# W2 read in pieces of 512 bytes, channel order restored in the PSUM write

### What is the reference?

```python
inner = relu(einsum('bnesd,esdf->bnesf', permuted, W1) + b1)
result_permuted = einsum('bnesf,esdf->bnesd', inner, W2) + b2    # W2: 32 x 4 x 512 x 32, fp32, 8.4 MB
result = einsum('bnesd,bntes->bntd', result_permuted, perm)
x = x + tanh(g_ffn[0]) * result
```

### What was edited?

The split of the channel index in a quarter goes from (half t, y, e) to (y, t, e): partition y holds the four neighbouring channels 4y to 4y+3 where it held two pairs from the two halves. A contiguous piece in memory so becomes 4 x 32 x 4 = 512 bytes where it was 256. The two loads of a quarter are now the two halves of the experts (c) where they were the two halves of the channels. The transposes write `w2T` in the order (t, y, e) as before, which now is not the order of the channels; each matmul reads `w2T` contiguously and writes its 128 columns to PSUM by a pattern: for each t, 32 pairs of numbers, 16 bytes from one pair to the next.

```diff
-    w2_v = a["L0_ffn_W2"].rearrange("g s (q t y e) f -> s q t y g (e f)", q=4, t=2, e=2)
+    w2_v = a["L0_ffn_W2"].rearrange("g s (q y t e) f -> s q y g (t e f)", q=4, t=2, e=2)
...
-        w2_raw = answers[:, :, :, :, :].rearrange("p h d n e -> p (h d n e)").rearrange("p (q t g e f) -> p q t g e f", q=4, t=2, g=NG, e=2)
+        w2_raw = answers[:, :, :, :, :].rearrange("p h d n e -> p (h d n e)").rearrange("p (q g t e f) -> p q g t e f", q=4, t=2, g=NG, e=2)
...
-                def load_w2(q, t):
+                def load_w2(q, c):
+                    gs = slice(c * KG, (c + 1) * KG)
                     for s in range(S):
-                        sp.dma_start(w2_raw[s * 32:(s + 1) * 32, q, t, :, :, :].rearrange("y g e f -> y g (e f)"),
-                                     w2_v[s, q, t]).then_inc(w2_in[2 * q + t], 16)
+                        sp.dma_start(w2_raw[s * 32:(s + 1) * 32, q, gs, :, :, :].rearrange("y g t e f -> y g (t e f)"),
+                                     w2_v[s, q, :, gs, :]).then_inc(w2_in[2 * q + c], 16)
...
                 def turn_w2(q):
-                    for t in range(2):
-                        dve.wait_ge(w2_in[2 * q + t], 64)
+                    for c in range(CB):
+                        dve.wait_ge(w2_in[2 * q + c], 64)
+                        gs = slice(c * KG, (c + 1) * KG)
+                        to = w2T[:, gs, q * QW:(q + 1) * QW].rearrange("p g (t y e) -> p g t y e", t=2, e=2)
                         for e in range(2):
-                            at = q * QW + t * QP + e
-                            ins = dve.transpose(w2T[:, :, at:at + QP - 1:2], w2_raw[:, q, t, :, e, :])
+                            ins = dve.transpose(to[:, :, :, :, e], w2_raw[:, q, gs, :, e, :])
                         ins.then_inc(w2_turned, 1)
...
-                                    mm = pe.matmul(ps[64 * c:64 * c + 64, (n + i) % RING, x * QW:(x + 1) * QW],
+                                    out = ps[64 * c:64 * c + 64, (n + i) % RING, x * QW:(x + 1) * QW]
+                                    mm = pe.matmul(out.rearrange("p (y t e) -> p t y e", t=2, e=2),
                                                    wide[par][at, g, :, :].rearrange("p e n -> p (e n)"),
-                                                   w2T[at, g, q * QW:(q + 1) * QW], start=True, stop=True)
+                                                   w2T[at, g, q * QW:(q + 1) * QW].rearrange("p (t y e) -> p t y e", t=2, e=2),
+                                                   start=True, stop=True)
```

### Where does the old version spend its time?

The page is one execution under the profiler, slowest core; times in us unless marked ns, Lnnn a source line. Parts: engine busy times, 40 slices in busy tenths (PEclk is TensorE's granted clock), DMA queues, the critical chain, the costliest instruction groups (busy, mean ns, idle before and its releaser), DMA issues. The chain is left out here.

```text
span 1855.0 us, 46434 instructions
## 1 busy us (share of the span) xinstructions
PE 1726.7 (93%) x18368; PEld 1526.9 (82%) x18368; DVE 1157.9 (62%) x2096; ACT 725.1 (39%) x1459; POOL 484.2 (26%) x546
## 2 busy tenths in 40 slices
PE   8999999999999999999999999999748997399898
PEld 6898999998999998999998999998636776366665
DVE  4566667666666666666666666666423443487576
ACT  3343344343344343344343344343213443255454
POOL 0224223224223224322224322223033330021120
PEclk9999999999999999999999999999868999599999
DMA  6122232222232222232222232221195223965554
GB/s 197 55 74 79 87 104 95 73 73 78 86 104 95 73 73 78 85 103 96 73 73 78 86 103 96 73 73 36 34 288 150 69 69 77 176 163 149 144 158 141
DMA packets 190768, 186.44 MB, mean 101 GB/s; under 512 B 76320, under 2 KB 154656, under 8 KB 186528
## 3 DMA queue, kind: packets, MB, share of 16 engines
q1 hardware_dynamic: 190656, 184.74, 33.5%
HBM read 135.16 MB, written 49.55 MB: 100 GB/s over the span
## 5 line engine op out<-in xcount | busy, mean ns | idle before, releaser
L480 POOL TENSOR_TENSOR ctxL<-ctx_raw,ctxH 125x512 fp32r<-125x512 f32 x192 | 253.5, 1355 | 36.6 <-ACT ctxH L568 36.6
L728 PE MATMUL ps<-probsTL,ctxH 125*128 125x224 f32 x768 | 216.3, 282 | 0.0
L496 ACT ACTIVATE probs<-ps,exp_shift 128x750 f32<-128x750 f32 x64 | 56.7, 886 | 403.8 <-DVE exp_shift L601 403.8
L730 PE MATMUL ps<-probsTH,ctxH 125*128 125x224 f32 x768 | 210.7, 274 | 0.0
L729 PE MATMUL ps<-probsTH,ctxL 125*128 125x224 f32 x768 | 210.1, 274 | 0.0
L473 POOL TENSOR_TENSOR x<-x,out_bias_row 128x512 f32<-128x512 f32 x64 | 81.1, 1289 | 450.9 <-DMA x<-in_x 442.9
L1400 PE MATMUL ps_down<-w2T,hidden_wide 64*64 64x128 f32 x3584 | 125.4, 289 | 59.4 <-DVE w2T L1333 37.1
L1400 PEld LDWEIGHTS ps_down<-w2T,hidden_wide 64*64 64x64 f32 x3584 | 108.8, 143 | 83.5 <-issue 80.8
L728 PE MATMUL ps<-ctxTL,atH 128*96 128x376 f32 (+1 forms) x512 | 172.6, 337 | 0.9 <-DVE x L638 0.9
L729 PE MATMUL ps<-ctxTH,atL 128*96 128x376 f32 (+1 forms) x512 | 171.1, 334 | 0.0
L730 PE MATMUL ps<-ctxTH,atH 128*96 128x376 f32 (+1 forms) x512 | 170.8, 334 | 0.0
(11 more groups left out here) (141 smaller groups left out, 4090.2 us busy)
## 6 DMA issues: line engine op xcount, KB each, us to landing
ctx_raw<-in_ctx SPq DMA_DIRECT2D x32, 1500.0 KB
x_pairs<-x_scratch SPq DMA_DIRECT2D x56, 256.0 KB, 3.7
out<-x_pairs SPq DMA_DIRECT2D x56, 256.0 KB, 2.4
tok<-halves_scratch SPq DMA_DIRECT2D x3, 3584.0 KB, 29.1
xn<-in_x SPq DMA_DIRECT2D x32, 256.0 KB, 3.1
x<-in_x SPq DMA_DIRECT2D x32, 256.0 KB, 4.3
x_scratch<-x SPq DMA_DIRECT2D x32, 256.0 KB, 2.0
halves_scratch<-token_halves SPq DMA_DIRECT2D x32, 256.0 KB, 2.9
```

Of the source, the lines that this page charges most:

```text
L480: pool.tensor_tensor(ctxL[:, c, :], ctx_raw[1 - par][:, c, :], ctxH[:, c, :].bitcast(F32), ALU.subtract).then_inc(ctx_low, 1)
L496: act.activation(probs[0:n, q, :].rearrange("p (a b) -> p a b", b=KH), score_view(q), ACT.Exp, bias=shift[0:n, q, 1:2], scale=SCALE, accum ...
L728: pe.matmul(out, lh, rl, start=first, stop=False)
L730: return pe.matmul(out, lh, rh, start=False, stop=last)
```

### How long did it take before?

| | |
|---|---|
| median of three runs | 1854.55 us |
| profiled execution, its own time | 1856.86 us |
| its span | 1855.0 us |
| PE busy in the span | 1726.7 us (93%) |
| line 1400, matmuls of the second product | 3,584, 125.4 us busy |
| line 1314, ScalarE out of PSUM | 224, 121.4 us busy |
| line 1352, VectorE turns answers | 28, 127.5 us busy |
| chain that ended last, line 1400 | 4% of the span |
| chain that ended last, line 1429 | 3% of the span |
| chain that ended last, line 1214 (W2 issues) | 1% of the span |

### What was predicted before the run?

At the start of the down stage the kernel waits for W2; 6.1 us (quarters 1 and 2), 3.0 us (quarter 0) and perhaps 1 us (last landing) make about 10 us of 1854.55: 1845 us, range 1840 to 1852.

### Faster or slower?

Change in run time: -0.2%.

With the change the kernel takes 1851.18 us (median of 20 runs, 1847.62 to 1857.73) beside 1855.51 us for the kernel before in as many runs. The ratio is 0.998, 95% interval 0.9971 to 0.999: a gain of 4.3 us, clear of the noise. The profiled execution's span is 1851.9 us.

The account below looks back on a forecast made before the run.

Parts of the forecast that it names:

- the rate that a 512-byte piece was given: W2 loads, down stage: doubling pieces to 512 bytes lifts some 200 GB/s to the token load's 282 GB/s.
- the term for quarter 0: Two first W2 loads, 1.05 MB each: 3.7 us for 5.2 us, 3.0 us less if the hidden load hides none.
- That longer pieces help at all: W2 loads: pieces of 512 for 256 bytes move faster, with bytes, number of loads, transposes and matmuls kept.
- 6.1 us from the rate: W2 quarters 1 and 2, 4.2 MB: at 282 GB/s they take 14.9 us for 21.0 us.
- a quicker last landing: W2 loads: the landing after the last issue shortens by perhaps 1 us.
- That the gain would reach the end: After TensorE goes on at 1631.48, engines work without W2, so what is saved before 1617.88 should reach the end.
- quarter 3 gave nothing by itself: Quarter 3 of W2: gives nothing, since VectorE's turning of the answers stands before it.
- The way to the slower side: PSUM writes in pairs 16 bytes apart halve TensorE's pace: some 70 us would show, about 1915 us; slower: 0.10.

### Why was the prediction wrong?

Forecast were 1845 us, in a range of 1840 to 1852, and a gain of about 10 us; measured were 1851.18 us and a gain of 4.3 us, 0.2%. A change within 0.3% had been given a chance of only 0.13. That the time lies in the range is owed to the range's width: its slow end stood some 2.5 us below the 1854.55 us of the kernel before, so that much smaller gains than the one forecast fell into it too.

**The main cause: the rate that a 512-byte piece was given.** The forecast took the 282 GB/s at which the stage before loads its tokens, in pieces of 512 bytes, for the price of any 512-byte piece, and so gave the W2 loads a step from 200 to 282 GB/s. In the changed kernel they ran at 213. Each W2 transfer fills 32 partitions, the token transfer 128, and the forecast compared the pieces and not the partitions. With each W2 transfer spread over 128 partitions, and the pieces left at 512 bytes, the loads ran at 292 GB/s and the kernel took 1848.25 us; with the same memory read into 32 partitions it was 218 GB/s and 1852.39 us; and the token load of the kernel before, cut into transfers of 32 partitions, fell from 282 to 206 GB/s and cost 17.7 us. The Trainium skill (SBUF — State Buffer, Door 1: The DMA port swizzle) states that a transfer into partitions 0 to 31 reaches 8 of 16 ports, whose asymptote it puts at about 218 GB/s; the 206 to 218 GB/s of the transfers of 512-byte pieces to 32 partitions here agree with that. That the ports are the mechanism no run here shows directly: none fills 64 partitions, or 32 that stand apart, which would tell the number of partitions from their place.

The rate is the largest part of what was missing, but not all of it. From the issue of the first W2 load to the point where TensorE goes on with the last of W2's four quarters (quarter 3, counted from 0) the changed kernel needed 3.86 us less than the one before, and the kernel with W2 over 128 partitions 8.86 us less; in the median times it is 4.3 and 7.35 us (for the 7.35, six runs, the interval runs from 5.6 to 12.2 us). So even at the rate that was assumed some 9 us came in the trace and not 10; the term for quarter 0, below, is about 1 us short.

**That longer pieces help at all** was right, but most of it comes only with transfers over 128 partitions. From 256 to 512 bytes the rate went from 200 to 213 GB/s into 32 partitions and from 216 to 292 into 128. Either limit alone holds it near 210, and lifting one uncovers the other. The Trainium skill (DMA: Bandwidth & Descriptors, Specifications) names 512 bytes as the least transfer for line rate; into 128 partitions, 216 against 292 GB/s agrees with it.

**The sum.** For quarters 1 and 2 the forecast had 6.1 us from the rate and about 1 us from a quicker last landing. From the start of the 24 loads of quarters 1 to 3 to the last transposes of quarter 2 the changed kernel saved 2.05 us, and with W2 over 128 partitions, at 292 GB/s and so near the 282 assumed, it saved 6.98 us. Together these two terms were so right for their rate, and the rate was wrong. The 1 us by itself rested on no row: the median time from issue to landing of a W2 transfer rose from 5.6 to 6.7 us with the change, and was 5.0 us over 128 partitions.

```profile
answers<-in_L_ffn_W SPq DMA_DIRECT2D x32, 256.0 KB, 5.6
...
answers<-in_L_ffn_W SPq DMA_DIRECT2D x32, 256.0 KB, 6.7
```

(The first row is of the kernel before, the second of the changed one, both from 1556 to 1650 us.) For the two loads of quarter 0 the forecast had 3.0 us, if the load of hidden values between them hid nothing. From the first of them to the start of the 24 loads 1.74 us were saved, and hardly more over 128 partitions (17.50 us, 1.96 saved). There the term itself was too large. The last part of that stretch is the issuing of choices and biases, which hardly depends on W2's rate: 8.8 us before, 8.2 after and 8.4 over 128 partitions. The part ahead of it, in which the hidden values are loaded too, took 10.5, 9.4 and 9.0 us; no run shows how much of W2's own gain the hidden load took there.

**That the gain would reach the end** was right. From TensorE's start with quarter 3 to the end there are 223.5 us before, 223.8 us after, and 223.7 us with W2 spread over 128 partitions. (It was 224.6 us in the run that read the same memory into 32 partitions, and 227.3 us in the one with 256-byte pieces over 128.) And quarter 3 gave nothing by itself, as forecast: from the last transposes of quarter 2 to that start it is 15.90 us before and 15.83 us after.

**The way to the slower side** did not come. It held that writing PSUM in pairs of numbers 16 bytes apart might halve TensorE's pace. 64 matmuls took 1.98 us at 1631.48 us of the kernel before and 1.98 us at 1628.14 us of the changed one, and all 3,584 were busy for 125.4 and 124.4 us:

```profile
L1403 PE MATMUL ps_down<-w2T,hidden_wide 64*64 64x128 f32 x3584 | 124.4, 287 | 56.3 <-DVE w2T L1335 36.3
```

The Trainium skill (PSUM — Partial Sum Buffer, Specifications) says of PSUM's 8-byte lines that any non-contiguous pattern slows matmuls significantly. For fp32 pairs, each of which fills 8 bytes, the trace shows nothing of that, and the measurement decides.

### What carries over to other kernels?

Before one load's rate is taken as the price for another, compare the shape of both ends: the length of a piece and the number of partitions that one transfer fills. Two limits that lie close together hide each other: the W2 load ran at 200 GB/s with pieces of 256 bytes into 32 partitions, undoing either one gave 6 to 9%, and undoing both 46% (292 over 200). The mean time of a packet shows such a second limit at once; it is the queue's share, times 16 engines, times the length of the window, over the number of packets. Had it stayed at 27.8 ns when the pieces doubled, the rate would have doubled at the same overlap, but it went to 45.6.

### What did the hardware show that had not been expected?

- A packet of 512 bytes took 45.6 ns when its transfer filled 32 partitions and 32.7 ns when it filled 128; one of 256 bytes 27.8 and 24.4 ns. The spread counts for much more with the longer piece. (Packets overlap: together they took 119 to 138% of the 16 engines' time in these windows.)
- Four transfers to four different groups of 32 partitions, issued one behind another on one queue, did not together reach the rate of transfers over 128: 213 against 292 GB/s, both in pieces of 512 bytes.
- TensorE's fp32 writes to PSUM in pairs 16 bytes apart cost nothing that the trace shows: 1.98 us for 64 matmuls either way, and 223.8 us for 223.5 from the start with quarter 3 to the end.
